# A decoder layer's expert tiles: straight-line code and 48 offset registers on TensorE

**Profile.** How to read it: one execution, slowest core, us unless ns; L and a number is a source line. 1 busy time by engine, 2 the same in 40 slices (tenths; PEclk the granted TensorE clock), 3 DMA queues, 4 the chain that set the end, 5 groups by cost and what they waited for, 6 DMA issues and landing times.

```text
span 846.6 us, 25570 instructions
## 1 busy us (share of the span) xinstructions
PE 674.6 (80%) x9669; PEld 575.2 (68%) x9670; DVE 554.8 (66%) x1666; ACT 449.5 (53%) x1665; POOL 421.1 (50%) x385
## 2 busy tenths in 40 slices
PE   1566899999999998989987689838884787887990
PEld 0355788888888877778876567626754787887760
DVE  3685678888888786777864479996463445466522
ACT  2355678777877676767876265516431233333330
POOL 1253557666776665556662411140577700363274
PEclk9986899999999999999998999968786889899995
DMA  9930000000000000000002400000113323344322
GB/s 271 288 113 2 2 3 3 3 3 3 3 3 3 3 2 4 2 3 3 3 3 79 121 1 0 0 1 1 35 50 108 110 84 93 93 125 121 102 77 61
DMA packets 58603, 42.12 MB, mean 50 GB/s; under 512 B 5882, under 2 KB 53762, under 8 KB 58500
## 3 DMA queue, kind: packets, MB, share of 16 engines
q1 hardware_dynamic: 53952, 31.17, 12.8%
q0 software_dynamic: 4096, 8.40, 3.3%
q10 hardware_dynamic: 452, 1.13, 0.4%
HBM read 22.59 MB, written 18.09 MB: 48 GB/s over the span
## 4 chain that ended last, share of the span: by engine, by line
PE 58%; DVE 14%; issue 11%; POOL 8%; ACT 5%; DMA 3%; DVEq 0%; POOLq 0%; SPq 0%; ACTq 0%
PE banks L1228 7%; PE banks L1271 5%; PE banks L1528 5%; PE banks L1243 4%; PE banks L1283 4%; PE banks L1182 4%; POOL x_rows L482 4%; POOL arena_c L499 3%; PE banks L1183 3%; PE banks L1184 3%; PE banks L1251 3%; PE banks L1512 3%; PE banks L1291 2%; PE banks L1523 2%; ACT arena_b L551 2%
## 5 line engine op out<-in xcount | busy, mean ns | idle before, releaser
L416 POOL TENSOR_TENSOR arena_a<-arena_a 128x1024 f32<-128x1024 f32 x64 | 152.5, 2384 | 47.0 <-DVE arena_a L827 47.0
L551 ACT ACTIVATE arena_b<-banks,negmax 128x128 f32<-128x128 f32 (+1 forms) x512 | 168.3, 365 | 4.9 <-DVE negmax L843 4.9
L827 DVE TENSOR_TENSOR arena_a<-banks,tabs 128x1024 f32<-128x1024 f32 x128 | 150.9, 1215 | 10.0 <-PE banks L1184 7.6
L422 POOL TENSOR_TENSOR arena_b<-arena_b,rsums 128x384 f32<-128x384 f32 x128 | 103.6, 831 | 93.2 <-DVE rsums L853 93.2
L551 ACT ACTIVATION_READ_ACCUMULATOR arena_b<-banks,negmax 128x1 f32 x512 | 119.1, 233 | 0.0
L499 POOL DMA_INDIRECT arena_c<-y_rows,dest x64 | 60.9, 951 | 97.7 <-DMA y_rows<-arena_a 72.8
L561 ACT ACTIVATE arena_b<-banks 128x384 f32<-128x384 f32 x128 | 56.9, 499 | 87.9 <-PE banks L1271 87.6
L703 ACT ACTIVATE arena_a<-banks 128x256 f32<-128x256 f32 x90 | 34.5, 384 | 115.9 <-PE banks L1528 96.9
L482 POOL DMA_INDIRECT x_rows<-arena_c,dest x64 | 62.3, 973 | 56.9 <-DVE dest L1068 37.7
L838 DVE TENSOR_TENSOR banks<-banks,mask_h 128x256 f32<-128x256 f32 x128 | 53.9, 421 | 42.5 <-PE banks L1251 42.5
L1109 DVE CAST x_tile_hi<-banks 128x128 fp32r<-128x128 f32 x90 | 26.2, 291 | 79.2 <-PE banks L1512 64.5
(11 more groups left out here) (207 smaller groups left out, 1641.7 us busy)
## 6 DMA issues: line engine op xcount, KB each, us to landing
x_rows<-zeros SPq DMA_DIRECT2D x2, 2880.0 KB, 14.3
arena_a<-x_rows SPq DMA_DIRECT2D x30, 192.0 KB, 2.8
y_rows<-arena_a SPq DMA_DIRECT2D x30, 192.0 KB, 2.2
xs<-in_x SPq DMA_DIRECT2D x4, 512.0 KB, 7.5
arena_b<-in_w SPq DMA_DIRECT2D x1, 2048.0 KB, 8.4
out_x<-xs SPq DMA_DIRECT2D x8, 256.0 KB, 2.5
x_rows<-arena_c,dest POOLq DMA_INDIRECT x64, 2.2
arena_c<-y_rows,dest POOLq DMA_INDIRECT x64, 2.5
```

The source lines that it names most:

```text
L416: nc.gpsimd.tensor_tensor(qkT[:, s % 2, a], parts[:, m % 2, 0], parts[:, m % 2, 1], ALU.add).then_inc(rope_done, 1)
L422: nc.gpsimd.tensor_tensor(blocks, blocks, rsums[:, t % 2, a].unsqueeze(2).broadcast_to([P, BLOCKS, HT]), ALU.mult)\
L551: last = nc.scalar.activation(probs[:, t % 2, a, stretch(n)], bank(S_BANK + a)[:, stretch(n)], ACT.Exp, bias=negmax[:, a, n:n + 1], accum_ ...
L827: nc.vector.tensor_tensor(parts[:, m % 2].rearrange("p u h (n t) -> p (u h) n t", t=2 * T)[:, two], raw.unsqueeze(1).broadcast_to([P, 2, G ...
```

**Timings so far.**

| what | value |
|---|---|
| time, median of 3 runs | 845.93 us (840.1 to 849.1) |
| the profiled execution: its own time / span of the profile | 848.44 us / 846.6 us |
| TensorE matmul busy | 674.6 us (80%) |
| TensorE weight loads busy | 575.2 us (68%) |
| VectorE busy | 554.8 us (66%) |
| ScalarE busy | 449.5 us (53%) |
| GpSimd busy | 421.1 us (50%) |
| mean granted TensorE clock | 0.918 of full speed |
| chain that ended last, by engine | PE 58%, DVE 14%, issue 11%, POOL 8%, ACT 5%, DMA 3% |

**Task.**

```python
def _ffn(xn, rw, W1, W2):                      # W1: 128x256, W2: 256x128
    ms = jnp.mean(xn * xn, axis=-1, keepdims=True)
    h = xn * jax.lax.rsqrt(ms + RMS_EPS) * rw
    return jax.nn.silu(h @ W1) @ W2
...
gates = jax.nn.softmax(xf @ router_w, axis=-1)
top_v, top_i = jax.lax.top_k(gates, TOP_K)     # TOP_K = 2 of 14
masked = jnp.zeros_like(gates).at[jnp.arange(N)[:, None], top_i].set(top_v)
masked = masked / (masked.sum(axis=-1, keepdims=True) + EPS)
routed = jax.vmap(lambda rw_, W1_, W2_: _ffn(xf, rw_, W1_, W2_))(rms_w, w1, w2)
routed_out = jnp.einsum('end,ne->nd', routed, masked)
```

**Modification.** The loop over the turns on TensorE is written out as 94 slots of straight-line code (90 tiles and the 4 slots in which the pipeline drains). The offsets lie in 48 registers (`HELD`) instead of 12. They are loaded at two places: 48 offsets ahead of slot 0, in two loads of 24, and the other 42 between slots 48 and 49, in two loads of 21 into registers 0 to 41. The loads' source address is now a constant. The matmuls, their order and all waits between engines are the same; the loops of the other engines are not touched.

```diff
@@ -1489,14 +1489,18 @@
             shared(3, 5)
 
             w2_flat = w2_sb.rearrange("p n c e -> p (n c e)")
-            registers = [pe.alloc_register(f"w_offset_{k}") for k in range(LAG + TURN - 1)]
-
-            def experts_of(first, count):
-
-                pe.reg_load(registers[0:count], w_offset[0:1, bass.ds(first, count)])
-                return [pe.snap(r, min_val=0, max_val=(ROUTED - 1) * HID) for r in registers[0:count]]
-
-            def tile_slot(s, offsets):
+            HELD = TILES + LAG - 1
+            registers = [pe.alloc_register(f"w_offset_{n}") for n in range(HELD)]
+            offsets = {}
+
+            def load_experts(first, count):
+
+                for r in range(0, count, count // 2):
+                    pe.reg_load(registers[r:r + count // 2], w_offset[0:1, LAG + first + r:LAG + first + r + count // 2])
+                for r in range(count):
+                    offsets[first + r] = pe.snap(registers[r], min_val=0, max_val=(ROUTED - 1) * HID)
+
+            def tile_slot(s):
 
                 if s.has(0) or s.has(3):
                     if s.at_least(-2):
@@ -1519,7 +1523,7 @@
                         pe.wait_ge(tile_activated, s.count(-3))
                     if s.has(1):
                         h, r = bank(3 + s.k % 3)[:, 0:HID], (s.k - 1) % 3
-                        cols = bass.ds(offsets[s.k + LAG - 1], HID)
+                        cols = bass.ds(offsets[s.count(-1)], HID)
                         nc.tensor.matmul(h, x_tile_hi[:, r, :], w1_hi[:, cols], start=True, stop=False)
                         nc.tensor.matmul(h, x_tile_hi[:, r, :], w1_lo[:, cols], start=False, stop=False)
                         last = nc.tensor.matmul(h, x_tile_lo[:, r, :], w1_hi[:, cols], start=False, stop=True)
@@ -1527,23 +1531,18 @@
                         for c in range(CH):
                             last = nc.tensor.matmul(bank(3 + s.k % 3)[:, HID:HID + E],
                                                     h_tileT[:, (s.k - LAG) % 3, c * P:(c + 1) * P],
-                                                    w2_flat[:, bass.ds(offsets[s.k] + c * E, E)],
+                                                    w2_flat[:, bass.ds(offsets[s.count(-LAG)] + c * E, E)],
                                                     start=(c == 0), stop=(c == CH - 1), skip_group_check=True)
                     last.then_inc(tile_multiplied, 1)
 
             pe.wait_ge(plan_ready, 2)
             pe.wait_ge(w1_split, 2)
             pe.wait_ge(shared_added, EARLY)
-            offsets = experts_of(0, LAG + TURN - 1)
-            for k in range(TURN):
-                tile_slot(Tile(k, 0), offsets)
-            with pe.Fori(1, 2 * TURNS) as i:
-                offsets = experts_of(i * TURN, LAG + TURN - 1)
-                for k in range(TURN):
-                    tile_slot(Tile(k, i), offsets)
-            offsets = experts_of(ALL_TILES, LAG)
-            for k in range(LAG):
-                tile_slot(Tile(k, 2 * TURNS), offsets)
+            load_experts(0, HELD)
+            for n in range(ALL_TILES + LAG):
+                if n == HELD + 1:
+                    load_experts(HELD, ALL_TILES - HELD)
+                tile_slot(Tile(n % TURN, n // TURN))
 
             pe.wait_ge(tile_copied, ALL_TILES + LAG - 1)
             pe.wait_ge(tile_activated, ALL_TILES + LAG - 1)
```

**Forecast.** The tiles' stage was taken as bound almost wholly by TensorE: 25.2 us of stops plus 14 of clock, 39, less 8 for the new stop, leaves 31; another way gave 29. Taking 30, it predicted 816 us, between 807 and 830.

**Effect.** The kernel now needs 3.7% less time.

The change makes the kernel faster: 815.02 us (median of 4 runs, 805.19 to 818.01) against 843.01 us before on the same chip (median of 4, 837.68 to 849.1). The ratio is 0.963, with a 95% interval of 0.950 to 0.975.

A forecast was written before the change was run, and what follows sets the result against it.

The forecast's parts named there:

- Nine stops, 25.2 us in all: Between turns in the routed experts' tile stage TensorE stands still for register loads, at most 3.4 us each; all go.
- The lower clock behind seven long stops: In the tiles' stage, long stops also lower TensorE's granted clock; removing that gains about 7 x 2 = 14 us.
- The new stop: Between slots 48 and 49 the second pair of loads stops TensorE, costing 8 us with the clock.
- The first pair of loads is hidden: Ahead of slot 0, the first loads fall into TensorE's wait for the first tile and cost nothing.
- The gain reaches the end: After the last tile's store, last gathers, combining and store keep their length, so the whole gain, about 30 us, counts.
- Straight-line code might starve TensorE: Rival: over 94 slots instruction waits of about 0.5 us each return 47 us, giving about 862 us; given little chance.

**Why the prediction was right, and what it did not see.**

The prediction was 816 us, between 807 and 830; 815.02 us were measured.

**The main cause.** The kernel before loaded 12 registers of TensorE from SBUF ahead of each turn of nine tiles, at addresses 36 bytes apart. Seven of the nine loads between turns started at no multiple of 16 bytes and took 2.87 to 3.36 us, the other two 0.85 us; TensorE stood still meanwhile, and the granted clock fell behind each of the seven long stops (0.79 to 0.89 over the turn) and behind neither of the short ones (1.00). The change takes all nine loads out of the stage and puts two in. That the address is the cause is shown by two kernels that differ in it alone, both with the loop and all eleven loads kept: with every load at a multiple of 16 bytes the kernel took 813.64 us, with the table 4 bytes further on and all loads of 12 registers off such a multiple 847.14 us, the kernel before beside them 841.16 us.

**Nine stops, 25.2 us in all, lie between the turns and go.** Right. The only stop left that the trace puts to no other engine is one of 7.5 us.

**The lower clock behind seven long stops is worth 2 us each, 14 us.** Right in kind and a little high. The stage became 30.2 us shorter. Stops fell by 25.2 - 7.5 = 17.7 us, so 12.5 us are the rest, above all the clock; with some 1.9 us that two slots at 2.13 instead of 1.2 us cost behind the new stop, that is about 14 us, but the straight-line code is in it. Without that, in the loop with all loads aligned, the stage was 26.8 us shorter than before (125.2 against 152.0), of which 14.4 us are stops: 12.4 us are left, 1.8 us for each of the seven. Between the two kernels with the table aligned and 4 bytes further on the same sum gives 30.0 - 18.4 = 11.6 us for nine long stops, 1.3 us each. So 2 us a stop was no constant: with the table 4 bytes further on, two of eight turns kept the full clock.

**The new stop: two loads, at most 2 x 3.4 us, and 2 us of clock, together 8 us.** The size missed slightly: the stop alone is 7.47 us, over the bound. The two loads are not alike and hold 21 registers, not 12. The first starts at byte 208 and took 1.64 us; the second starts at byte 292 and took 5.37 us. A price for each load was the wrong unit: it goes by registers and by the start. With the same 42 registers split 24 and 18, both aligned, the stop was 4.1 us. That the 8 us came near the 7.5 + 1.9 us measured is in part luck: the loads hold nearly twice the registers that the bound was read from, and one of them happened to start at a multiple of 16 bytes. Two loads like the slow one would have made some 10.7 us without the clock, an estimate from its 5.37 us.

**The first pair of loads is hidden.** Right: they took 1.90 and 1.75 us from 628.2 us on, and the first tile arrived at 639.6 us.

**The gain reaches the end.** Right: from the last tile's store to the end 51.1 us passed before and 51.0 us after, and in the tiles' stage TensorE waited for no gather.

**Straight-line code might starve TensorE.** It did not: in 17 us from 673 to 690 us matmuls were busy for 17.00 us. The page of the profile shows 78 packets in the instruction queue instead of 71.

**Not seen: why some stops were short.** The prediction laid the stops on the loads but read their two lengths off without asking. It was the stops of 1.2 and 3.2 us under the same code that held the cause, and with it a smaller change with nearly the same gain: 26.8 us of the stage's 30.2. Nor did it part the loop from the loads: with the loop written out and the loads left as they were, the stage took 149.1 us against 152.0 before. Turns at the same granted clock were 0.10 to 0.18 us shorter, so straight-line code by itself gave some 1.4 us of 30, and the rest of the 2.9 us is mostly the clock of a single execution. That kernel as a whole took 832.97 us, 8 us less than before; about 5 us of that lie ahead of the stage, in code that was not touched, and stay open.

The Trainium skill, "Runtime: NRT & Kernel Launch", section "Instruction fetch mechanics", says that a taken branch whose target isn't in the current two pages stalls for a fetch, and that kernels prefer full unrolling therefore. For this loop the trace shows no such stall: with aligned loads the stops at the jump were 1.2 us, of which the load was 0.86 us, and the branch took 0.21 us.

**What to carry to other kernels.**

Where a sequencer loads several registers at once from SBUF inside a loop, look at the single loads and not at their median, and lay the table so that each load starts at a multiple of 16 bytes; a padded copy of the table does it. When one instruction comes in two lengths, tabulate address, size and neighbours before rewriting the code around it. A stop of an engine has to be priced with the slower clock behind it, and that part varies from stop to stop.

**What the runs showed of the hardware.**

- In the loop most loads of 12 registers took 0.85 us from a multiple of 16 bytes (71 ns a register) and 2.87 us otherwise (239 ns), the first ones up to 1.16 and 3.36 us; 21 registers took 1.64 and 5.37 us (78 and 256 ns), 4 registers 0.34 and 1.01 us. With the loop written out the loads of 12 took 1.16 to 1.23 and 3.03 to 3.41 us, and a load of 18 from a multiple of 16 bytes took 1.97 us (110 ns a register); what adds to them is open. Rows at other multiples of 16 bytes are as quick as at multiples of 64: in the aligned table the rows start 48 bytes apart. That `w_offset` itself starts at such a multiple follows from the pattern only.
- The Trainium skill, "Runtime: NRT & Kernel Launch", section "Instruction fetch mechanics", gives about 200 ns a register for TENSOR_LOAD, even in bulk, and speaks of registers loaded from HBM. The loads here are from SBUF: the misaligned ones, at 239 ns and more, come near that figure; the aligned ones, at 68 to 110 ns, do not, and for them the measurement decides.
- The Trainium skill, "SBUF — State Buffer", section "Specifications (TRN2)", names lines of 16 bytes in SBUF, with a penalty for each crossing to a new one. The size agrees with the step found. But 12 aligned registers fill three lines and 12 misaligned ones touch four, so the count of lines does not give a factor of 3.4 by itself; the mechanism was not shown.
- The branch of the loop on TensorE's sequencer took 0.21 us where it jumped and 0.08 us where it did not.
- Stops of up to 1.2 us between turns of 11 us left the granted clock at 1.00 throughout eight turns; stops of 3.2 us brought it down, to 1.2 GHz for a part of the turn, in six of eight turns (0.80 to 0.89) and not in the other two.
